# Attention stage of a one-core block kernel: the query load moved from the beginning of a unit to its middle

## The chip, the cores and the metric

The kernel runs as one program on one core of one Trainium2 chip. The metric is the device time of one execution in microseconds. Before the change three executions took 5490.38, 5492.07 and 5493.19 us; the median, 5492.07 us, is the time to compare with.

## What is computed

The reference is one transformer block on x of shape (4, 2048, 512) in fp32. What matters here is the attention half and the shared part of the feed-forward half, because both are computed in the stage that the change touches:

```
xn = layernorm(x)
q, k, v = split(xn @ Wqkv)
k, v = compress(k), compress(v)              # 2048 keys -> 512 keys
k, v = concat(null_k, k), concat(null_v, v)
dots = einsum('bhid,bhjd->bhij', q, k) * 512**-0.5, masked causally
out = softmax(dots) @ v
out = real(fft(fft(out @ W_out + b_out)))
shared = (silu(xn @ sh_gate_w) * (xn @ sh_up_w)) @ sh_down_w
routed = 64 experts, 8 per token
result = x + out + shared + routed
```

There are 4 batches, 16 heads of 32 columns, and 2048 tokens in each batch. Products of fp32 values that need the precision are made from a high and a low part, so q is held in DRAM as `q_hi` and `q_lo`.

## The kernel before, in words

The program has four stages, one after the other: a (layernorm, projections, router), b (attention and the shared feed-forward), e (the experts) and c (the transforms and the output). The change is in stage b, the function `stage_b` from line 716.

**Units.** Stage b goes through 64 units (`NU`). A unit u is one chunk of 512 queries of four heads; four consecutive units share the keys of one batch and four heads, and their position in the four is n = u % 4. A unit is cut into 12 slots. In each slot TensorE runs six matmuls of the shared feed-forward (line 1437 for gate and up, line 1459 for down) and, between them, pieces of the attention. In slots 0 to 7 of unit u it computes the scores of the **next** unit, u + 1 (`scores`, line 1364), from which VectorE takes row maxima; with the maxima of unit u it computes the transposed scores of unit u (line 1382), ScalarE exponentiates them, GpSimd masks the diagonal block, and TensorE multiplies with the values (`values`, line 1403). The first of those products of a unit stands in slot 6, whatever n is, and raises the semaphore `pv_done`. Slot 10 ends with `scores_null` (line 1388), the last reader of the unit's queries. Even units are gate units and odd units carry the down products: two units make one step of 512 rows of the feed-forward.

**Queries.** The queries lie in three buffers used in turn, `q[u % 3]`. `load_q(v)` (line 883) fills the buffer of unit v by three transfers of 256 KB on SyncE's queue, each into 32 partitions: `q_hi` twice, `q_lo` once (line 890). The buffer was last used by unit v - 3, so the load waits until `scores_null` of that unit is done (line 887). The queries of unit u + 2 are first read by `scores(u + 2, 0)`, in slot 0 of unit u + 1, behind the six feed-forward matmuls of that slot; TensorE waits there for all three transfers (line 1358).

**SyncE's queue.** All transfers of the stage but GpSimd's scatter are issued by SyncE in program order, and each wait in this order holds back everything behind it. Before the change a unit issues, in this order: `load_q(u + 2)`; at n = 0 the keys and values of the next four units (`load_kv`); in even units the store of the finished step's rows (`store_x`, 1 MB); one small table at every third unit (`load_group`); the store of the attention output of unit u - 1 (`store_att`, 256 KB, which waits for GpSimd); in even units the next rows (`load_x`, 1 MB, line 932); in odd units the transposed activations of the next step (`load_xT`, high and low part, 1 MB each, line 926). A few units also load weights of the feed-forward (`load_raw`, 512 KB a call, lines 914 and 919): unit 0 two, unit 28 two, units 30 and 31 two each. A `load_raw` waits until VectorE has split the weights that lie in its buffer.

The six matmuls at the beginning of an even unit read the activations that `load_xT` of the unit before has brought (line 1428). The lines of the issue loop before the change:

```
for u in range(NU):
    s, gate = steps(u)
    if u + 2 < NU:
        load_q(u + 2)
    if u % NCH == 0 and u // NCH + 1 < ITEMS:
        load_kv(u // NCH + 1)
```

Of the kernel before, what the change touches and what calls it, by code (L numbers as in the profile page):

```python
# [96 lines left out]
NU = ITEMS * NCH  # L97
# [618 lines left out]
def stage_b(nc, t, early):  # L716
    ctx = ExitStack()
    with ctx:
# [71 lines left out]
        pv_done = sem("pv_done")  # L790
# [41 lines left out]
        def t_null(u):  # L832
            return t_first(u + 1) - 1

        def pv_first(u):
            return sum(v % NCH + 1 for v in range(u))
# [29 lines left out]
        def steps(u):  # L866

            return u // 2, u % 2 == 0
# [13 lines left out]
        def _(sp):  # L882
            def load_q(u):
                r, g, n = u % 3, u // NCH, u % NCH
                b, c = g // DC, g % DC
                if u >= 3:
                    sp.wait_ge(t_filled, t_null(u - 3) + 1)
                lo_ = b * SEQ + n * QC
                for i, part in enumerate(("q_hi", "q_hi", "q_lo")):
                    sp.dma_start(q[r][i * DH:(i + 1) * DH, :, :].bitcast(F32),  # L890
                                 t[part][c, :, lo_:lo_ + QC].rearrange("(h r) n -> r h n", r=DH)).then_inc(q_in[r], 16)

            def load_kv(g):
                r, b, c = g % 2, g // DC, g % DC
                if g >= 2:
                    sp.wait_ge(t_filled, t_null((g - 1) * NCH - 1) + 1)
                    sp.wait_ge(pv_done, pv_first((g - 1) * NCH))
                for i, part in enumerate(("kc_hi", "kc_lo", "kc_hi")):
                    sp.dma_start(kc[r][i * DH:(i + 1) * DH, :, :].bitcast(F32),
                                 t[part][c, :, b * NC:(b + 1) * NC].rearrange("(h r) n -> r h n", r=DH))\  # L900
                        .then_inc(kv_in[r], 16)
                sp.dma_start(vc[r][:, :, :],
                             t["vc"][b * NC:(b + 1) * NC, c * P:(c + 1) * P].rearrange("(n p) d -> p n d", p=P))\
                    .then_inc(kv_in[r], 16)

            def load_raw(i):
                r = raw[i % 2]
                hf, j = i // 6, i % 6
                if i >= 2:
                    sp.wait_ge(w_lo_ready, i - 1)  # L910
                if j < HJ:
                    cols = slice(hf * HALF + j * P, hf * HALF + (j + 1) * P)
                    for a, src in enumerate((t["sh_gate"], t["sh_up"])):
                        sp.dma_start(r[:, a * DC * P:(a + 1) * DC * P].rearrange("p (k n) -> p k n", k=DC),
                                     src[:, cols].rearrange("(k p) n -> p k n", p=P)).then_inc(raw_in[i % 2], 16)
                else:
                    for a in range(2):
                        row = hf * HALF + (2 * (j - HJ) + a) * P
                        sp.dma_start(r[:, a * DIM:(a + 1) * DIM], t["sh_down"][row:row + P, :]).then_inc(raw_in[i % 2], 16)

            def load_xT(s):
                if s:
                    sp.wait_ge(u_filled, HJ * s)
                cols = slice(s % NSTEP * TB, (s % NSTEP + 1) * TB)
                for dst, src in ((xT_hi, t["xT_hi"]), (xT_lo, t["xT_lo"])):
                    sp.dma_start(dst[:, :, :].bitcast(F32), src[:, :, cols].rearrange("c p n -> p c n")).then_inc(xT_in, 16)

            def load_x(s):
                rows = slice(s % NSTEP * TB, (s % NSTEP + 1) * TB)
                if s:  # L930
                    sp.wait_ge(base_out, 16 * s)
                sp.dma_start(x[:, :, :], t["x" if s < NSTEP else "base0"][rows, :].rearrange("(i p) c -> p i c", p=P))\
                    .then_inc(x_in, 16)

            def store_x(s):
                rows = slice(s % NSTEP * TB, (s % NSTEP + 1) * TB)
                sp.wait_ge(y_emptied, TPB * (s + 1))
                sp.dma_start(t["base0"][rows, :].rearrange("(i p) c -> p i c", p=P), x[:, :, :]).then_inc(base_out, 16)

            def store_att(u):  # L940
                g, n = u // NCH, u % NCH
                b, c = g // DC, g % DC
                lo_ = b * SEQ + n * QC
                sp.wait_ge(att_ready, u + 1)
                sp.dma_start(t["attT"][c, :, lo_:lo_ + QC], att[u % 2][:, :]).then_inc(att_out[u % 2], 16)

            def load_group(g):
                r = g % 2
                if g >= 2:
                    sp.wait_ge(group_done, (g - 1) * GOPS)  # L950
                cols = slice(g * 4 * EXPERTS, (g + 1) * 4 * EXPERTS)
                sp.dma_start(pos[r][:, :, :].rearrange("p a e -> p (a e)"), t["pos"][:, cols]).then_inc(group_in[r], 16)
# [3 lines left out]
            sp.sem_inc(raw_in[0], 32)  # L956
            load_xT(0)
            load_q(1)
            load_raw(1)
            load_x(0)  # L960
# [9 lines left out]
            sp.dma_start(t["blk"].rearrange("a (p j) -> (a p) j", p=P), bexpi[:, :]).then_inc(out, 16)  # L970
            for u in range(NU):
                s, gate = steps(u)
                if u + 2 < NU:
                    load_q(u + 2)
                if u % NCH == 0 and u // NCH + 1 < ITEMS:
                    load_kv(u // NCH + 1)
                if u == 0:
                    load_raw(4)
                    load_raw(5)
                if gate and s:  # L980
                    store_x(s - 1)
                if u % GU_UNITS == 1 and 2 <= u // GU_UNITS + 1 < NG:
                    load_group(u // GU_UNITS + 1)
                if u:
                    store_att(u - 1)
                if gate and s:
                    load_x(s)
                if u == NU // 2 - 4:
                    load_raw(6)
                    load_raw(7)  # L990
                if not gate and s + 1 < 2 * NSTEP:
                    load_xT(s + 1)
                if u in (NU // 2 - 2, NU // 2 - 1):
                    load_raw(2 * u - NU + 12)
                    load_raw(2 * u - NU + 13)
            store_x(2 * NSTEP - 1)
            store_att(NU - 1)
            for r in range(2):
# [1355 lines left out]
```

## Time and profile before

| what | before |
|---|---|
| time, median of three | 5492.07 us |
| the profiled execution's own time | 5493.19 us |
| its span in the trace | 5491.4 us |
| TensorE busy in the whole span | 5376.7 us (98%) |
| stage b (768 to 2500 us), TensorE busy | 1699.27 of 1732.00 us |
| mean granted TensorE clock | 0.993 of 2.4 GHz |

The profile was taken from one execution, whose own time is 1.8 us above its span and 1.1 us above the median. In its rows PE is TensorE, PEld its weight loads, DVE VectorE, ACT ScalarE, POOL GpSimd, and SPq the issuing queue of SyncE. A busy time of TensorE counts overlapping matmuls once. In the windows a clock of 1.00 is 2.4 GHz and 0.50 is 1.2 GHz.

### The profile page before, as it was taken

The numbers are of one execution on the slowest core, as the hardware profiler recorded it, in microseconds if no ns is written. First come the engines' busy times: TensorE is split into PE (matmuls) and PEld (weight loads), VectorE is DVE, ScalarE is ACT, GpSimd is POOL, SyncE is SP. The second block draws the span as 40 slices with busy tenths as digits, with TensorE's granted clock in tenths as the row PEclk, the third lists the DMA queues.
The fourth block names the chain that finished last, engine by engine and source line by source line (L and its number), as shares of the span: only waits on it lengthen the run. The fifth ranks groups of instructions, "written<-read, shape, count | busy, mean of one in ns | idle before, by whom it ended". The sixth has DMA issues, their size and how long they took to land. (4 is left out here: it accounts for less than half of the span.)

```text
span 5491.4 us, 101177 instructions
## 1 busy us (share of the span) xinstructions
PE 5376.7 (98%) x32816; PEld 4520.7 (82%) x32816; DVE 3930.0 (72%) x7327; ACT 2582.0 (47%) x3753; POOL 3000.0 (55%) x2620
## 2 busy tenths in 40 slices
PE   8999989999999999998999999999999999999999
PEld 7888866666666666676999999999999999999886
DVE  7777757877788787776667676666666766666665
ACT  3222223333343333334666666666666666666410
POOL 1222213565566666113777777777777777777514
PEclk9999989999999999999999999999999999999999
DMA  6555454444445444443676677778797676676748
GB/s 222 180 178 180 179 166 132 118 134 124 133 133 148 122 137 123 132 122 98 133 157 111 135 146 156 154 143 184 157 224 158 134 150 138 136 155 113 172 156 290
DMA packets 475980, 832.20 MB, mean 152 GB/s; under 512 B 56212, under 2 KB 157317, under 8 KB 473134
## 3 DMA queue, kind: packets, MB, share of 16 engines
q1 hardware_dynamic: 334894, 538.05, 30.7%
q0 software_dynamic: 140928, 292.13, 29.5%
q8 instruction: 88, 1.44, 0.1%
q14 instruction: 70, 0.57, 0.0%
HBM read 499.54 MB, written 330.47 MB: 151 GB/s over the span
## 5 line engine op out<-in xcount | busy, mean ns | idle before, releaser
L1701 POOL DMA_INDIRECT mid_base<-e_rows,e_ox x556 | 1181.8, 2126 | 370.1 <-POOL e_ox L1696 265.6
L1812 DVE TENSOR_TENSOR e_wgu_lo<-e_wgu,e_wgu_hi 128x2048 fp32r<-128x2048 f32 x278 | 637.4, 2293 | 807.4 <-ACT e_wgu_hi L1735 807.4
L1689 POOL DMA_INDIRECT e_xg<-mid_xn,e_ix x556 | 619.1, 1113 | 338.7 <-POOL e_ix L1686 228.7
L1748 ACT CAST e_xT_hi<-e_ps_t 128x512 fp32r<-128x512 f32 x556 | 299.1, 590 | 954.6 <-PE e_ps_t L1878 954.6
L1025 POOL DMA_INDIRECT mid_ids<-b_pairs,b_cell x512 | 611.5, 1194 | 148.9 <-issue 147.7
L1891 PE MATMUL e_ps_g<-e_xT_hi,e_wgu_hi 128*128 128x256 f32 x2224 | 653.2, 294 | 1.7 <-issue 1.7
L1891 PE MATMUL e_ps_g<-e_xT_lo,e_wgu_hi 128*128 128x256 f32 x2224 | 630.1, 283 | 0.0
L1891 PE MATMUL e_ps_g<-e_xT_hi,e_wgu_lo 128*128 128x256 f32 x2224 | 630.0, 283 | 0.0
L1891 PE MATMUL e_ps_u<-e_xT_hi,e_wgu_lo 128*128 128x256 f32 x2224 | 629.4, 283 | 0.0
L1891 PE MATMUL e_ps_u<-e_xT_lo,e_wgu_hi 128*128 128x256 f32 x2224 | 629.4, 283 | 0.0
L1891 PE MATMUL e_ps_u<-e_xT_hi,e_wgu_hi 128*128 128x256 f32 x2224 | 629.4, 283 | 0.0
L1149 DVE CUSTOM_DVE_ANT_0 b_ps_s<-b_ps_s,ab_mask,ab_s_null 128x32 f32<-128x32 f32 (+15 forms) x1024 | 460.0, 491 | 128.5 <-PE b_ps_s L1364 123.4
L1735 ACT CAST e_wgu_hi<-e_wgu 128x2048 fp32r<-128x2048 f32 x278 | 531.7, 1912 | 22.8 <-DMA e_wgu<-in_up_w 22.8
L1903 PE MATMUL e_ps_y<-e_wd_hi,e_hT_hi 128*128 128x512 f32 x1112 | 436.2, 392 | 0.0
L1903 PE MATMUL e_ps_y<-e_wd_lo,e_hT_hi 128*128 128x512 f32 x1112 | 436.0, 392 | 0.0
L1903 PE MATMUL e_ps_y<-e_wd_hi,e_hT_lo 128*128 128x512 f32 x1112 | 433.6, 390 | 0.0
L1891 PEld LDWEIGHTS e_ps_g<-e_xT_hi,e_wgu_hi 128*128 128x128 f32 x2224 | 426.8, 192 | 2.1 <-issue 2.1
L1891 PEld LDWEIGHTS e_ps_g<-e_xT_lo,e_wgu_hi 128*128 128x128 f32 x2224 | 428.1, 192 | 0.0
L1891 PEld LDWEIGHTS e_ps_g<-e_xT_hi,e_wgu_lo 128*128 128x128 f32 x2224 | 427.2, 192 | 0.0
L1891 PEld LDWEIGHTS e_ps_u<-e_xT_hi,e_wgu_lo 128*128 128x128 f32 x2224 | 427.0, 192 | 0.0
L1891 PEld LDWEIGHTS e_ps_u<-e_xT_hi,e_wgu_hi 128*128 128x128 f32 x2224 | 427.0, 192 | 0.0
L1891 PEld LDWEIGHTS e_ps_u<-e_xT_lo,e_wgu_hi 128*128 128x128 f32 x2224 | 427.0, 192 | 0.0
(283 smaller groups left out, 13288.8 us busy)
## 6 DMA issues: line engine op xcount, KB each, us to landing
b_xT_hi<-mid_xT_hi SPq DMA_DIRECT2D x32, 1024.0 KB, 6.0
b_xT_lo<-mid_xT_lo SPq DMA_DIRECT2D x32, 1024.0 KB, 8.2
mid_base<-b_x SPq DMA_DIRECT2D x32, 1024.0 KB, 7.1
e_wgu<-in_gate_w SPq DMA_DIRECT2D x62, 512.0 KB, 5.2
e_wgu<-in_up_w SPq DMA_DIRECT2D x62, 512.0 KB, 6.7
e_wd<-in_down_w SPq DMA_DIRECT2D x62, 512.0 KB, 4.9
ec_cell<-mid_base SPq DMA_DIRECT2D x88, 256.0 KB, 5.0
b_q<-mid_q_hi SPq DMA_DIRECT2D x84, 256.0 KB
```

Of the source, the lines that this page charges most:

```text
L1025: pool.indirect_dma_start(t["ids"], bass.IndirectOffsetOnAxis(ap=cell[r][:, i:i + 1], axis=0), pairs[r][:, i, :], None).then_inc(scattered ...
L1149: dve.tensor_tensor_reduce(S[:, 0:w_], S[:, 0:w_], mask[:, NC - w_:NC], 1.0, null_of(u)[:, qt, h:h + 1], ALU.add, ALU.max, mx[:, qt, h:h + ...
L1689: pool.indirect_dma_start(xg[s][:, i, :], None, t["xn"], bass.IndirectOffsetOnAxis(ap=ix[s][:, i:i + 1], axis=0))\
L1701: pool.indirect_dma_start(t[f"base{i}"], bass.IndirectOffsetOnAxis(ap=ox[s][:, i:i + 1], axis=0), rows[s][:, i, :], None, compute_op=ALU.a ...
L1735: act.copy(wgu_hi[s][:, :], wgu[s][:, :]).then_inc(gu_hi_ready, 1)
L1748: act.copy(xT_hi[s][:, i * DC // 2 * RB:(i + 1) * DC // 2 * RB], ps_t[i][:, :]).then_inc(xT_hi_ready, 1)
L1812: dve.tensor_tensor(wgu_lo[s][:, :], wgu[s][:, :], wgu_hi[s][:, :].bitcast(F32), ALU.subtract)\
L1891: last = pe.matmul(dst[s][:, h * RB:(h + 1) * RB], w[s][:, w0:w0 + P], x[s][:, x0:x0 + RB], start=k == 0 and n == 0, stop=k == DC - 1 and ...
L1903: last = pe.matmul(ps_y[i][:, :], x[s][:, h0:h0 + P], w[s][:, h * DIM:(h + 1) * DIM], start=h == 0 and n == 0, stop=h == HC - 1 and n == 2)
```

## The change

`load_q(u + 2)` is no longer the first call in the issue loop of unit u but the last one, behind `store_att`, `load_x` or `load_xT`, and behind `load_raw` where a unit has one. The load also gets a second wait: for the first value product of unit u (slot 6), so that it is never issued ahead of the middle of the unit. The first two loads (units 0 and 1) stay where they were.

```
             def load_q(u):
                 r, g, n = u % 3, u // NCH, u % NCH
                 b, c = g // DC, g % DC
+                if u >= 2:
+                    sp.wait_ge(pv_done, pv_first(u - 2) + 1)
                 if u >= 3:
                     sp.wait_ge(t_filled, t_null(u - 3) + 1)
...
             for u in range(NU):
                 s, gate = steps(u)
-                if u + 2 < NU:
-                    load_q(u + 2)
                 if u % NCH == 0 and u // NCH + 1 < ITEMS:
                     load_kv(u // NCH + 1)
...
                 if u in (NU // 2 - 2, NU // 2 - 1):
                     load_raw(2 * u - NU + 12)
                     load_raw(2 * u - NU + 13)
+                if u + 2 < NU:
+                    load_q(u + 2)
             store_x(2 * NSTEP - 1)
```

SyncE's queue in units 29 and 30, before. `b_q1`, `b_q2` and `ab_q` are the three query buffers, so they tell the units apart: `b_q1` is for unit 31, `b_q2` for unit 32, `ab_q` for unit 33:

```order
L890 DMA b_q1<-mid_q_hi 32x4x512 x2
L890 DMA b_q1<-mid_q_lo 32x4x512
L945 DMA mid_attT<-b_att0 128x512
L926 DMA b_xT_hi<-mid_xT_hi 128x4x512
L926 DMA b_xT_lo<-mid_xT_lo 128x4x512
L890 DMA b_q2<-mid_q_hi 32x4x512 x2
L890 DMA b_q2<-mid_q_lo 32x4x512
L938 DMA mid_base0<-b_x 128x4x512
L945 DMA mid_attT<-b_att1 128x512
L932 DMA b_x<-in_x 128x4x512
L914 DMA ab_raw<-in_sh_gate 128x4x128
L914 DMA ab_raw<-in_sh_up 128x4x128
```

The same queue and units after the change (lines are two higher):

```order
L947 DMA mid_attT<-b_att0 128x512
L928 DMA b_xT_hi<-mid_xT_hi 128x4x512
L928 DMA b_xT_lo<-mid_xT_lo 128x4x512
L892 DMA b_q1<-mid_q_hi 32x4x512 x2
L892 DMA b_q1<-mid_q_lo 32x4x512
L940 DMA mid_base0<-b_x 128x4x512
L947 DMA mid_attT<-b_att1 128x512
L934 DMA b_x<-in_x 128x4x512
L916 DMA ab_raw<-in_sh_gate 128x4x128
L916 DMA ab_raw<-in_sh_up 128x4x128
L916 DMA b_raw1<-in_sh_gate 128x4x128
L916 DMA b_raw1<-in_sh_up 128x4x128
```

In unit 29 the queries for unit 31 now stand behind the two activation transfers of the same unit. In unit 30 the queries for unit 32 stand behind all twelve rows shown and are the next to be issued; before, they were issued ahead of `store_x`.

SyncE's queue in unit 0, before:

```order
L969 DMA mid_used<-b_lastp 1x3
L970 DMA mid_blk<-b_bexpi 128x3
L890 DMA b_q2<-mid_q_hi 32x4x512 x2
L890 DMA b_q2<-mid_q_lo 32x4x512
L899 DMA b_kc1<-mid_kc_hi 32x4x512
L899 DMA b_kc1<-mid_kc_lo 32x4x512
L899 DMA b_kc1<-mid_kc_hi 32x4x512
L902 DMA b_vc1<-mid_vc 128x4x128
L919 DMA ab_raw<-in_sh_down 128x512 x2
L919 DMA b_raw1<-in_sh_down 128x512 x2
```

The same after the change:

```order
L971 DMA mid_used<-b_lastp 1x3
L972 DMA mid_blk<-b_bexpi 128x3
L901 DMA b_kc1<-mid_kc_hi 32x4x512
L901 DMA b_kc1<-mid_kc_lo 32x4x512
L901 DMA b_kc1<-mid_kc_hi 32x4x512
L904 DMA b_vc1<-mid_vc 128x4x128
L921 DMA ab_raw<-in_sh_down 128x512 x2
L921 DMA b_raw1<-in_sh_down 128x512 x2
L892 DMA b_q2<-mid_q_hi 32x4x512 x2
L892 DMA b_q2<-mid_q_lo 32x4x512
```

Here the keys and the down weights of the feed-forward move ahead of the queries for unit 2.

## Rows read from the trace of the kernel before

**Rows 1.** Windows: stretch, length, busy by engine (instructions), clock, DMA share, GB/s; stage b.
```profile
768.00:2500.00 1732.00, 1699.27 (x8279) 1181.79 (x8280) 1361.89 (x3563) 655.72 (x1023) 848.53 (x831) 0.99 0.46 130
```

**Rows 2.** Waits of SyncE's queue: line, releaser, total us, times, longest us.
```profile
SPq L890 <- PE b_ps_t L1388: 527.2, 60, 10.6
```

**Rows 3.** Timeline of SyncE's queue: start us, us, issue; stage start, units 17 and 30.
```profile
769.27 0.50 SPq L926 DMA_DIRECT2D b_xT_lo<-mid_xT_lo  x1
...
1267.88 0.43 SPq L926 DMA_DIRECT2D b_xT_hi<-mid_xT_hi  x1
1268.36 0.57 SPq L926 DMA_DIRECT2D b_xT_lo<-mid_xT_lo  x1
...
1632.32 0.43 SPq L890 DMA_DIRECT2D ab_q<-mid_q_lo  x1
```

**Rows 4.** Timeline of TensorE: start us, us, matmul, [idle before, releaser]; the places spoken of.
```profile
781.40 0.45 PE L1364 MATMUL b_ps_s<-ab_kc,b_q 96*128 96x160 f32 x2 [0.59 <-DMA b_q<-mid_q_lo]
...
818.27 0.77 PE L1437 MATMUL b_ps_f<-b_xT_hi,b_wgu_hi 128*128 128x512 f32 x1 [4.24 <-DVE b_gated L1197]
...
1253.91 0.43 PE L1364 MATMUL b_ps_s<-ab_kc,ab_q 96*128 96x288 f32 x2
...
1267.52 1.06 PE L1403 MATMUL b_ps_o<-b_p_diag,ab_vc 128*32 128x512 f32 x8
...
1277.69 0.39 PE L1437 MATMUL b_ps_f<-b_xT_hi,b_wgu_hi 128*128 128x512 f32 x1
...
1279.06 0.55 PE L1364 MATMUL b_ps_s<-ab_kc,b_q 96*128 96x416 f32 x2
...
1291.90 0.49 PE L1364 MATMUL b_ps_s<-ab_kc,b_q 96*128 96x480 f32 x1 [0.16 <-DVE b_mx L1149]
...
1577.57 0.43 PE L1364 MATMUL b_ps_s<-b_kc,ab_q 96*128 96x288 f32 x2
...
1632.65 0.29 PE L1364 MATMUL b_ps_s<-ab_kc,b_q 96*128 96x32 f32 x2
...
1662.22 0.35 PE L1364 MATMUL b_ps_s<-ab_kc,ab_q 96*128 96x160 f32 x2
```

**Rows 5.** Issues: count, KB, us to landing; whole trace twice, then units 0, 49, 30.
```profile
b_xT_lo<-mid_xT_lo SPq DMA_DIRECT2D x32, 1024.0 KB, 8.2
ab_q<-mid_q_lo SPq DMA_DIRECT2D x21, 256.0 KB, 4.8
...
b_xT_lo<-mid_xT_lo SPq DMA_DIRECT2D x1, 1024.0 KB, 8.3
...
b_xT_lo<-mid_xT_lo SPq DMA_DIRECT2D x1, 1024.0 KB, 8.9
...
ab_q<-mid_q_lo SPq DMA_DIRECT2D x1, 256.0 KB, 6.3
```

**Rows 6.** Windows of 1 us each, columns as in rows 1.
```profile
775.00:776.00 1.00, 0.73 (x2) 0.55 (x2) 0.70 (x5) 0.00 (x0) 0.00 (x0) 0.50 1.05 395
...
778.00:779.00 1.00, 0.97 (x3) 0.81 (x3) 0.97 (x2) 0.90 (x1) 0.00 (x0) 0.50 1.07 215
...
817.00:818.00 1.00, 0.00 (x0) 0.00 (x0) 1.00 (x2) 0.98 (x1) 0.00 (x0) 0.98 0.13 29
...
821.00:822.00 1.00, 1.00 (x6) 0.91 (x5) 0.55 (x3) 0.15 (x1) 0.00 (x0) 0.81 0.00 0
...
1248.00:1249.00 1.00, 1.00 (x6) 0.82 (x5) 0.12 (x1) 0.00 (x0) 0.85 (x1) 1.00 0.05 4
...
1275.00:1276.00 1.00, 1.00 (x9) 0.82 (x7) 0.16 (x1) 0.00 (x0) 0.69 (x2) 1.00 0.50 165
...
1575.00:1576.00 1.00, 1.00 (x6) 0.79 (x6) 0.00 (x0) 1.00 (x1) 0.69 (x2) 1.00 0.16 35
...
1658.00:1659.00 1.00, 1.00 (x7) 0.83 (x6) 0.13 (x1) 0.77 (x1) 0.96 (x1) 1.00 0.83 289
```

**Rows 7.** Timeline of ScalarE, unit 0, columns as in rows 4.
```profile
813.49 1.05 ACT L1049 CAST b_wd_hi<-ab_raw 128x1024 fp32r<-128x1024 f32 x1 [3.65 <-DMA ab_raw<-in_sh_down]
```

More of the change, by code:

```diff
@@ L885, in load_q @@
                 b, c = g // DC, g % DC
+                if u >= 2:
+                    sp.wait_ge(pv_done, pv_first(u - 2) + 1)
                 if u >= 3:
@@ L972, in _ @@
                 s, gate = steps(u)
-                if u + 2 < NU:
-                    load_q(u + 2)
                 if u % NCH == 0 and u // NCH + 1 < ITEMS:
@@ L995, in _ @@
                     load_raw(2 * u - NU + 13)
+                if u + 2 < NU:
+                    load_q(u + 2)
             store_x(2 * NSTEP - 1)
```

## The prediction, made before the changed kernel was run

> **What bounds the kernel now.** I read the windows of the attention stage first. TensorE is busy for 1699 of its 1732 us at a granted clock of 0.99 of 2.4 GHz [rows 1], so an edit of SyncE's order is worth only what it adds to or takes from TensorE's 33 us of idle time here. Next, SyncE's own waits: `load_q` waits 527 us in 60 pieces for the last reader of its buffer [rows 2]. That large number costs nothing, because SyncE issues early and nothing behind these waits is late for TensorE. Then the two ends that decide: when a load is issued in the queue [rows 3], and when TensorE needs it [rows 4]. Today the queries of unit u + 2 are issued in the first microseconds of unit u and read one whole unit (some 27 us) later. After the change the room is half a unit, less what stands ahead in the queue.
>
> **How long the queries take in a queue.** Alone, the low part lands 4.8 us after its issue (median) [rows 5], and its issue starts about 0.9 us behind the first of the three, so 5.7 us in all. Behind other transfers there is one place in the trace that has the order of the change: at the start of the stage the queries for unit 1 are issued right behind both activation parts [rows 3]. The low activation part, issued at 769.27, landed 8.3 us later [rows 5], at 777.6; TensorE waited for the queries until 781.40, the only wait for queries in the stage [rows 4]. So they come 3.8 us behind the activations. The one-us windows say the same: while activations flow the core moves 395 GB/s, then, with the queries, 215 GB/s [rows 6], and 0.79 MB at 215 GB/s take 3.7 us. The change from one rate to the other is a step, not a mixture, so I take the queue as served in order. I use 3.7 us.
>
> The page "SBUF — State Buffer" of the Trainium skill (The DMA setup-cost knee) fits a transfer by about 2 us and its bytes at 436 GB/s. By this the three would add only 1.8 us, and would be in time below. The row of 215 GB/s speaks against it for these 32-partition transfers; the same page's table by partitions (Door 1: The DMA port swizzle) has about 218 GB/s as the limit for 32 partitions, which the trace agrees with.
>
> **The change part by part.**
>
> *Removed from the beginning of a unit:* three issues (1.2 us of SyncE) and a wait, 527 us in sum. Hidden: `store_x` behind it waits for VectorE's last sum, and `store_att` for GpSimd, in the same unit as before. Worth 0.
>
> *Added wait.* The first value product of unit 17 starts at 1267.52 and ends at 1268.58 [rows 4]; the issue of the activations ends at 1268.93 [rows 3]. So the new wait is over when SyncE comes to it. Behind it on the queue stand only the calls of the next unit, which have later conditions of their own. Worth 0.
>
> *Odd units with n = 1 (16 of them, u = 1, 5, ..., 61).* Unit 17 stands for all; in the 16 the distance from the issue of the high activation part to the first score of the next unit is 11.2 us within 0.1. Issue at 1267.88, low part at 1268.36 [rows 3], landing 8.2 us later (median of 32) [rows 5]: 8.7 us after the first issue. The queries add 3.7: 12.4. The need is at 1279.06 [rows 4], 11.2 after. **TensorE waits 1.2 us in each, 19.2 us in all.** Bounds for one wait: below 0 (queries at the rate of the activations, 2.0 us, land at 10.7), above 3.2 (the full 5.7 us of a lone load behind the landing). I take the place with the same order, since it is the nearest row. The wait is lost whole: VectorE's row maxima need the same scores, so it is held as long, and the later idle time of TensorE in such a unit that could give some back is only 0.16 us (1291.90) [rows 4].
>
> *Odd units with n = 3 (16).* They run more attention work behind the same issue; the distance to the need is 15.4 us against the same 12.4. Covered by 3 us. If the cover were gone, the price would be as at n = 1.
>
> *Even units (32).* Only 1.3 MB stands ahead. In unit 16 this traffic has ended at 1248.0 [rows 6]. A landing is seen about 1.0 us after the end of its traffic (unit 17: 1276.6 against about 1275.5) [rows 3, 5, 6], so the queries land at 1248.0 + 1.0 + 3.7 = 1252.7, and the need is at 1253.91 [rows 4]: covered by 1.2 us. At n = 2 the room is 2.7 us larger. Worth 0, the thinnest cover of the change.
>
> *Unit 28 (even, with two weight loads).* Their traffic ends at about 1575.1 [rows 6]; the queries land at 1575.1 + 1.0 + 3.7 = 1579.8, and the need is at 1577.57 [rows 4]: **2.2 us**.
>
> *Unit 30.* Its second weight load waits for VectorE's split late in the unit, and holds the queries for unit 32 behind it. Before, the queries for unit 33 happen to stand in just this place of the queue: their last issue is at 1632.32 [rows 3] and lands 6.3 us later [rows 5], at 1638.6. Unit 32's queries take that place, and are needed at 1632.65 [rows 4]: **6.0 us**. Such an idle time also costs clock: after the 4.24 us that end at 818.27 [rows 4] the granted clock had fallen to 1.2 GHz just before 818 and was back at about 821.4 [rows 6], so 3.1 us ran at half speed, 1.6 us lost. For the longer idle time here I take 2: 8.0 us together.
>
> *Unit 31 (n = 3 with weights).* Weights end at about 1659 [rows 6], queries land at 1663.7, need at 1662.22 [rows 4]: **1.5 us**.
>
> *Unit 0, the gain.* The down weights now go ahead of the queries for unit 2, so they land up to 3.7 us earlier. ScalarE waits 3.65 us for them [rows 7], and the chain from there ends in TensorE's idle time of 4.24 us at 818.27 [rows 4], with the half-speed 1.6 us behind. Between 0 and 5.8 us; I take **4 us back**, nearer the upper end because this landing was the last thing ScalarE waited for, but not all, since the next weights and the tanh are next on its queue.
>
> **Sum:** 19.2 + 2.2 + 8.0 + 1.5 - 4 = 26.9 us. The profiled execution took 5493.2 us and would take 5520.1; the median before is 1.1 us lower, so I forecast **5519 us**, 0.5% slower.
>
> **Rivals.**
>
> *A: in time, no change.* The point is the rate of the queries in the 16 units with n = 1: below 2.5 us behind the activations there is no wait. At 395 GB/s they need 2.0: nothing in the 16 units, 0.5 in unit 28, 6.0 - 1.7 + 1.6 = 5.9 in unit 30, 0 in unit 31, minus 4: +2.4, 5494 us, not slower by what can be measured. For it: transfers of several kinds can fill each other's gaps, and engines run idle at the end of the activations. Against it: the 215 GB/s window and the wait at 781.40. The skill's fit above would give this. 10%.
>
> *B: the queue is shared, not served in order.* Then activations and queries both land at 12.4 us, and the activations are needed first, at 1277.69 [rows 4], 9.8 us after the issue: 2.6 us in each of the 16 units, 41.6 in place of 19.2: +49, 5541 us. For it: the slowest of the activations (8.9 us) [rows 5] shows that there is some disturbance. Against it: the step in the rates at the stage's start. 8%.
>
> *C: each wait also costs clock.* 16 times 1.6 us more: 5545 us. Against it: no row shows a fall after an idle time as short as 1.2 us; the one I price came behind 4.24 us. 4%.
>
> *D: faster.* Unit 0 at its full 5.8 us, all else hidden: 5486 us, still within what counts as no change; for more there is no row. 2%.
>
> My forecast has the rest, 76%.
>
> **How the numbers follow.** A measurement of this kernel can tell about 0.2% (11 us) from no change. Low end of the forecast: 0.5 us in each of the 16 units (8), 1 + 6 + 0 elsewhere, minus 5: about +10. High end: the activations always at their slowest, 8.9 us, so 1.9 us in each (30), 3 + 9 + 3, minus 0: +45. The range takes this and rival B: 5500 to 5541 us. Outside it remain A, C and D, with 16%. Slower: forecast, B, C, less 3% for the forecast's lowest end: 0.85. Same: A, this end and part of D: 0.13. Faster: 0.02.
>
> **What would show it.** Right: in units 2, 6, ..., 62 TensorE's first score matmul is idle for about 1.2 us until a query transfer, with the distance from the activation issue at 12.4 us in place of 11.2; one wait of about 6 us near the middle of the stage with a fall of the clock behind it; two of 1.5 to 2.2 us around it; the landing of the activations unchanged at 8 to 9 us; less idle time in unit 0; the stage some 27 us longer than 1732, the other stages as before. Wrong: no waits on query transfers at n = 1 (A), waits on activations (B), the clock below 1.00 behind each wait (C), or waits in even units, whose cover of 1.2 us I may have read too kindly.

## The result and the profile after the change

The changed kernel takes 5540.04 us (median; 5528.99 to 5542.64) against 5491.38 us of the kernel before beside it (5488.32 to 5493.19): a ratio of 1.0086, with a 95% interval of 1.0075 to 1.0098. It is slower by 48.7 us. The direction and the range of the forecast hold (5500 to 5541), the range by one microsecond only: three of the seven executions lie above it, and its upper end had been set by a rival. The sum of the forecast's terms, 26.9 us, is little more than half of what was measured.

Stage b is taken here from the first score matmul of the stage to SyncE's issue of `e_blk<-mid_blk`, the first transfer of the next stage. It lasts 1762.2 us before and 1804.2 us after: **+42.0 us**. What follows it in the span takes 2960.4 and 2966.9 us. In the ten kernels of this study that part lies anywhere between 2956 and 2967 us, with the change at the upper end and no order by the edit, so I count these 6.5 us as variation between executions. The lower end of the interval, 41 us, allows that.

The window of stage b after, which answers to [rows 1]; it holds the same numbers of instructions on TensorE and VectorE:

```profile
768.00:2543.00 1775.00, 1711.23 (x8279) 1182.38 (x8280) 1367.14 (x3563) 655.98 (x1024) 849.87 (x831) 0.99 0.45 127
```

TensorE was idle for 33 us here before; now it is idle for 64 us. Its busy time has grown too, by 12 us, with the same instructions. The first is waiting; the second is partly clock, and the rest of it is not taken apart. The waits of TensorE after the change (line, releaser, total us, times, longest us):

```profile
PE b_ps_s L1366 <- DMA b_q<-mid_q_lo: 17.4, 12, 5.9
PE b_ps_s L1366 <- DMA ab_q<-mid_q_lo: 10.2, 8, 3.2
PE b_ps_f L1439 <- DMA b_xT_lo<-mid_xT_lo: 5.8, 7, 1.6
...
PE b_ps_f L1439 <- DVE b_gated L1199: 2.4, 2, 1.6
```

27.6 us go to queries in 20 places: the one at the stage's start (0.2, [rows 4] had 0.6), 16 at n = 1, and units 28, 30 and 31. That is the list of the prediction. The third line is new and was not forecast: seven waits on the activations themselves. Of the fourth line, 1.63 us stand at the end of unit 0, where 4.24 us stood before [rows 4]: that is the gain of unit 0. The places one by one, from TensorE's timeline (start us, us, matmul, [idle before, releaser]):

```profile
815.30 0.47 PE L1439 MATMUL b_ps_f<-b_xT_hi,b_wgu_hi 128*128 128x512 f32 x1 [1.63 <-DVE b_gated L1199]
...
1063.98 0.64 PE L1366 MATMUL b_ps_s<-ab_kc,b_q 96*128 96x416 f32 x2 [2.05 <-DMA b_q<-mid_q_lo]
...
1283.60 0.39 PE L1439 MATMUL b_ps_f<-b_xT_lo,b_wgu_hi 128*128 128x512 f32 x1
1283.83 0.39 PE L1439 MATMUL b_ps_f<-b_xT_hi,b_wgu_lo 128*128 128x512 f32 x1
1285.51 0.65 PE L1366 MATMUL b_ps_s<-ab_kc,b_q 96*128 96x416 f32 x2 [1.30 <-DMA b_q<-mid_q_lo]
...
1590.12 0.40 PE L1366 MATMUL b_ps_s<-b_kc,ab_q 96*128 96x288 f32 x1 [3.21 <-DMA ab_q<-mid_q_lo]
...
1654.48 0.40 PE L1366 MATMUL b_ps_s<-ab_kc,b_q 96*128 96x32 f32 x1 [5.87 <-DMA b_q<-mid_q_lo]
...
1688.19 0.34 PE L1366 MATMUL b_ps_s<-ab_kc,ab_q 96*128 96x160 f32 x1 [1.58 <-DMA ab_q<-mid_q_lo]
...
1960.99 0.50 PE L1439 MATMUL b_ps_f<-b_xT_hi,b_wgu_hi 128*128 128x512 f32 x1 [1.58 <-DMA b_xT_lo<-mid_xT_lo]
...
1963.24 0.46 PE L1366 MATMUL b_ps_s<-ab_kc,b_q 96*128 96x416 f32 x1 [0.59 <-DMA b_q<-mid_q_lo]
```

Four things are to be read here. Unit 0 waits 1.63 instead of 4.24 us. Unit 17, the forecast's example, waits 1.30 us; the queue's part of it is that the scores come 12.7 us after the first activation issue (1272.80), where 12.4 was forecast. A wait costs a little more than its length: the matmuls before it start 0.23 us apart and last 0.39, so without the wait the score would have started at 1284.06, and 1.45 us are lost. And in unit 41 (1960.99) TensorE waits twice, first for the activations, then for the queries behind them. SyncE's queue in units 17 and 41 (start us, us, issue):

```profile
1272.80 0.43 SPq L928 DMA_DIRECT2D b_xT_hi<-mid_xT_hi  x1
...
1949.06 0.34 SPq L947 DMA_DIRECT2D mid_attT<-b_att  x1
1949.45 0.43 SPq L928 DMA_DIRECT2D b_xT_hi<-mid_xT_hi  x1
1949.93 0.57 SPq L928 DMA_DIRECT2D b_xT_lo<-mid_xT_lo  x1
1950.60 1.16 SPq L892 DMA_DIRECT2D b_q<-mid_q_hi  x2
1951.80 0.53 SPq L892 DMA_DIRECT2D b_q<-mid_q_lo  x1
```

In unit 41 the low activation part is issued ahead of the queries and is still not there 11.06 us later, though nothing more stood just ahead of it than before the change: its other half and the store of the attention output (256 KB). Before, it landed 8.2 us after its issue, 8.9 in unit 49 [rows 5]. The trace also records when each transfer's 16 landing signals came, for units in which TensorE did not wait as well. By these records the low part landed 9.55 us after the beginning of its issue in the mean of the 31 odd units (7.87 to 11.02), where it had been 8.34 before (7.88 to 8.94). It is late in general, then, and not in seven units alone; that the queries behind it do this is tested below. In unit 41 fifteen of the 16 signals had come after 8.94 us and the last after 11.02. The one-microsecond windows (columns as in [rows 1]: the last three are clock, DMA share, GB/s) at a clock fall, in unit 17 and in unit 41:

```profile
1064.00:1065.00 1.00, 1.00 (x4) 0.65 (x4) 0.53 (x1) 0.10 (x1) 0.70 (x2) 1.00 0.99 301
1065.00:1066.00 1.00, 1.00 (x9) 0.16 (x8) 1.00 (x5) 0.98 (x2) 0.89 (x2) 0.82 0.79 264
1066.00:1067.00 1.00, 1.00 (x6) 0.57 (x3) 0.95 (x2) 0.00 (x0) 0.93 (x2) 0.50 0.06 11
...
1068.00:1069.00 1.00, 1.00 (x3) 0.78 (x3) 0.00 (x0) 0.00 (x0) 0.00 (x0) 0.50 0.03 8
1069.00:1070.00 1.00, 1.00 (x6) 0.84 (x5) 0.54 (x1) 0.11 (x1) 0.00 (x0) 0.97 0.00 0
...
1281.00:1282.00 1.00, 1.00 (x7) 0.83 (x5) 0.00 (x0) 0.73 (x1) 0.70 (x2) 1.00 1.07 199
1282.00:1283.00 1.00, 1.00 (x6) 0.83 (x5) 0.11 (x1) 1.00 (x1) 0.69 (x2) 1.00 1.09 217
...
1956.00:1957.00 1.00, 1.00 (x6) 0.81 (x6) 0.69 (x1) 0.00 (x0) 0.79 (x1) 1.00 1.07 398
1957.00:1958.00 1.00, 1.00 (x8) 0.86 (x7) 0.00 (x0) 0.17 (x1) 0.90 (x1) 1.00 1.15 234
1958.00:1959.00 1.00, 1.00 (x6) 0.81 (x5) 0.00 (x0) 1.00 (x1) 0.69 (x2) 1.00 1.12 171
```

Queries move at about 200 GB/s and activations at about 400, as before the change [rows 6]. In unit 41 the rate falls to that of the queries from 1957 on, but TensorE sees the activations only at 1960.99. And at 1065 the clock falls from 2.4 to 1.2 GHz although TensorE is running again: it had waited 2.05 us, until 1063.98. From 800 us on, and without the fall at the stage's end that every kernel here has, the clock fell three times in this execution: here, at 1591 behind the 3.21 us of unit 28, and from 1652 to 1659 in and behind the 5.87 us of unit 30. Before, it fell once in this stretch, at 818 in unit 0, and that fall is gone. (In the stage's first 30 us the clock is at 1.2 GHz for 19 us or more in every one of the ten kernels.) With one minus the granted clock summed over such windows, a short fall takes 1.7 us and the long one 3.4.

Where the 42.0 us lie can be read unit by unit, from the first feed-forward matmul of each unit (72 of them make a unit) to that of the next. Units 0 and 1 together are 5.1 us shorter than before. Units 29, 31 and 32, which read the queries that units 28, 30 and 31 load, are 15.5 us longer. The 16 units with n = 2, where the queries loaded at n = 1 are read, are 24.3 us longer, and the units with n = 1 ahead of them (but 1 and 29) 7.3 us; both together make 31.6 us. No other unit differs by more than 0.1 us.

### The profile page after: what moved, and what is told of

The parts are those of the page before. It is cut to its first block and busy times, and to the rows that moved or that the text cites. A ratio compares the mean times of both kernels' runs of the same rounds, so it can differ in the third digit from the quotient of the medians.

```text
span 5540.7 us, 101238 instructions
## 1 busy us (share of the span) xinstructions
PE 5386.8 (97%) x32816; PEld 4520.5 (82%) x32816; DVE 3938.7 (71%) x7327; ACT 2588.3 (47%) x3753; POOL 3007.1 (54%) x2620
## 5 line engine op out<-in xcount | busy, mean ns | idle before, releaser
L1439 PE MATMUL b_ps_f<-b_xT_hi,b_wgu_hi 128*128 128x512 f32 x1024 | 422.4, 412 | 8.4 <-DMA b_xT_lo<-mid_xT_lo 5.8
```

What stands on the lines that cost most here:

```text
L1439: last = pe.matmul(dst[:, :], wt[:, j, a, k, :], xt[:, k, :], start=k == 0 and n == 0, stop=k == DC - 1 and n == 2)
```

## The experiments

**Theory** after the result: the 42 us are the late queries, above all in the 16 units with n = 1; the 1.2 us for each are too small there, since the transfers hold each other up and some waits cost clock. **Rivals:** the units with weight loads cost more than forecast; the wait for the value product costs something; the queue's order as such (not what stands ahead in bytes) does it.

### The n = 1 units alone put back

In units with n = 1 the queries are issued first again; everywhere else as in the change.

```
+                early = u % NCH == 1
+                if u + 2 < NU and early:
+                    load_q(u + 2, True)
...
-                if u + 2 < NU:
+                if u + 2 < NU and not early:
                     load_q(u + 2)
```

(`load_q(v, True)` leaves out the new wait.)

> The changed kernel, but the odd units with n = 1 issue their query load at the beginning of the unit again, without the new wait. By my theory (what stands ahead of the queries in the queue makes them late in just these 16 units) the waits at n = 1 go and with them the 26 us that the 16 units grew by in the stage; the time is about 5513 us (changed kernel 5540, before 5491). By the rival (traffic in the middle of a unit slows the whole stage, whatever stands ahead of it) 16 of 62 loads give back a quarter of 49 us: about 5528.

Measured: 5505.75 us (5496.25 to 5507.95) against 5489.0, ratio 1.0032 (1.0021 to 1.0043). Stage b is 8.8 us longer than before. All waits on queries that are left, from TensorE's waits:

```profile
PE b_ps_s L1369 <- DMA ab_q<-mid_q_lo: 6.4, 2, 4.6
PE b_ps_s L1369 <- DMA b_q<-mid_q_lo: 6.4, 2, 5.6
```

They are units 28, 30 and 31, and 0.80 us in unit 32. No wait on activations is left. So the 16 units are worth about 42.0 - 8.8 = 33.2 us of the stage, and the waits on activations belong to them as well. This is a difference of single executions: here the n = 1 units are 3.3 us shorter than before, though no wait on transfers stood there before. The medians over the kernel before give 48.7 - 16.8 = 31.9 us, the unit lengths of the change 31.6.

### The units with weight loads alone put back

The same edit with `early = u in (28, 30, 31)`.

> The changed kernel, but units 28, 30 and 31, which also load weights, issue their query load at the beginning of the unit. By my theory this takes away the waits of 3.2, 5.9 and 1.6 us and the two falls of the clock behind the first two, 15 us in all: about 5525 us. By the rival three loads of 62 give back 2 us: about 5538.

Measured: 5525.86 us (5523.74 to 5532.52), ratio 1.0074 (1.0057 to 1.0091); stage b is 30.8 us longer than before. The three waits are gone, those at n = 1 stay (19.5 us on queries in 16 places, 7.8 us on activations in 8). The difference of the two stages, 42.0 - 30.8 = 11.2 us, comes near the forecast of 2.2 + 8.0 + 1.5 = 11.7, but by chance: the waits at n = 1 happen to be 4.8 us longer in this execution than in that of the change (27.3 against 22.5). Units 29, 31 and 32 themselves are 15.5 us longer than before in the change and 1.1 us longer here. The three waits in the change are 10.7 us, and the lowered clock in and behind them is 5.1.

### The queries behind the store, but ahead of the activations

```
                 if u:
                     store_att(u - 1)
+                if u + 2 < NU:
+                    load_q(u + 2)
                 if gate and s:
                     load_x(s)
...
-                if u + 2 < NU:
-                    load_q(u + 2)
```

The wait for the value product stays. If it is the lateness of the queries that costs, this should cure it; if it is bytes ahead in the queue, the activations are now the ones that come late.

> The changed kernel with the same wait for the middle of the unit, but the queries go ahead of load_x and load_xT (behind store_att). By my theory the activations now come 3.7 us later, 12.4 us after the place of their issue before, where they are needed after 9.8: 2.6 us of wait in each of the 16 units with n = 1 in place of about 1.6, no wait in units 28, 30, 31, unit 0 as in the changed kernel: 16 x 2.9 - 5 = +41, about 5533 us, with waits on activations and none on queries. If not the order but the lateness of the queries alone counted, the waits at n = 1 would be gone: about 5487 us.

Measured: 5555.81 us (5551.46 to 5560.63), ratio 1.0126 (1.0109 to 1.0143). The wait has changed sides, as expected (TensorE's waits, all of stage b on transfers):

```profile
PE b_ps_f L1439 <- DMA b_xT_lo<-mid_xT_lo: 46.7, 19, 3.8
...
PE b_ps_s L1366 <- DMA b_q<-mid_q_lo: 0.5, 1, 0.5
```

But it is 23 us slower than I expected. What I had not priced is the clock: it fell in 12 of these units. One of them, in TensorE's timeline:

```profile
1405.69 0.79 PE L1439 MATMUL b_ps_f<-b_xT_hi,b_wgu_hi 128*128 128x512 f32 x1 [3.19 <-DMA b_xT_lo<-mid_xT_lo]
1406.28 0.63 PE L1439 MATMUL b_ps_f<-b_xT_lo,b_wgu_hi 128*128 128x512 f32 x1
1406.71 0.63 PE L1439 MATMUL b_ps_f<-b_xT_hi,b_wgu_lo 128*128 128x512 f32 x1
```

Matmuls that lasted 0.39 us last 0.63. The windows lose 22.1 us in this way, against 1.7 before. The length of a wait alone does not decide it: waits of 2.89 us (1519) and 2.96 us (1749) had no fall behind them.

### The change without the new wait

```
-                if u >= 2:
-                    sp.wait_ge(pv_done, pv_first(u - 2) + 1)
```

> The changed kernel without the new wait for the first value product; the load stays the last call of the unit. By my theory the wait is over when SyncE comes to it, so nothing changes: 5540 us within 6. If the wait held the queue back, the waits at n = 1 get shorter by that amount: below 5530.

Measured: 5534.54 us (5534.32 to 5537.81), ratio 1.0087 (1.007 to 1.0104), like the change itself. The new wait is worth nothing that can be measured. TensorE waits 30.1 us on queries and 6.0 on activations here; falls of the clock stand behind waits of 1.68, 1.80 and 1.88 us. The issues view of this trace has the landing of the activations, late by 1.3 us in the median against the 8.2 us of [rows 5] (count, KB, us to landing):

```profile
b_xT_lo<-mid_xT_lo SPq DMA_DIRECT2D x32, 1024.0 KB, 9.5
```

### The queries ahead of the store

They stand behind `load_kv`, `store_x` and `load_group`, but ahead of `store_att`, which holds SyncE until GpSimd is done; without the new wait.

```
+                if u + 2 < NU:
+                    load_q(u + 2)
                 if u:
                     store_att(u - 1)
...
-                if u + 2 < NU:
-                    load_q(u + 2)
```

> The load stands behind load_kv, store_x and load_group but ahead of store_att, and has no new wait, so SyncE still issues it in the first half of the unit (in unit 0 behind the down weights). By my theory no wait on queries is left in units 1 to 62 and unit 0 keeps its gain of 4.8 us: about 5486 us (before 5489 to 5491), 0.1% faster. By the rival that a place behind other transfers costs by itself: some share of 49 us, above 5500.

Measured: 5485.54 us (5482.9 to 5492.39) against 5488.68 (5484.41 to 5498.02), ratio 0.9993 (0.9984 to 1.0002). No wait on queries is left, and the whole loss is gone. So a place behind other transfers does not cost by itself. The loss comes where the queries are issued only after `store_att` lets go, in one stretch with the activations.

### Unit 0 alone

The kernel before, with only the queries of unit 2 moved behind the down weights.

```
-                if u + 2 < NU:
+                if u and u + 2 < NU:
                     load_q(u + 2)
...
                     load_raw(5)
+                    load_q(2)
```

> The kernel before, with the one load of unit 0 moved behind that unit's two weight loads; all others as before. By my theory ScalarE's wait of 3.65 us for the down weights goes and the stage gets 4.8 us shorter, the clock stays up at 818: about 5486 us. By the rival (TensorE then waits for something else in unit 0) the stage gets shorter by less than 2 us.

Measured: 5486.73 us (5481.54 to 5490.2), ratio 0.9993 (0.9984 to 1.0002). The time does not resolve a gain of this size. The trace has it: the idle time in unit 0 that was 4.24 us [rows 4] is 0.99, and the clock does not fall there. Stage b is 2.5 us shorter; units 0 and 1 are so by 4.7 us (5.1 in the change), and other units, where nothing was changed, take 2 us back. From TensorE's timeline:

```profile
814.85 0.47 PE L1438 MATMUL b_ps_f<-b_xT_hi,b_wgu_hi 128*128 128x512 f32 x1 [0.99 <-DVE b_gated L1198]
```

### More bytes ahead of the queries

The change, with another 128 KB into 16 partitions that nothing reads, issued ahead of each `load_q`. SyncE also waits for the last such transfer before it issues the next, which is not shown here. The computation is the same.

```
+                    sp.dma_start(kc[1][KM:KM + 16, :, :].bitcast(F32),
+                                 t["q_hi"][0, 0:64, 0:QC].rearrange("(h r) n -> r h n", r=16)).then_inc(more_in, 16)
                     load_q(u + 2)
```

> The changed kernel with one more transfer of 128 KB into 16 otherwise unused partitions ahead of every query load; nothing reads it. By my theory it takes about 1.2 us of the queue (half the rate of 32 partitions), so the waits at n = 1 get 1.2 us longer, which is 19 us, and most of them now also cost clock, as waits of 1.5 us and more did in the runs before (1.7 us each): up to 27 more; units 28, 30, 31 give 4. About 5575 us (changed kernel 5535 to 5540). By the rival that only the lateness of the issue counts: 5545 at most.

Measured: 5569.77 us (5555.15 to 5577.65), ratio 1.0141 (1.0123 to 1.016). TensorE's waits on transfers:

```profile
PE b_ps_s L1372 <- DMA b_q<-mid_q_lo: 27.3, 17, 6.7
PE b_ps_s L1372 <- DMA ab_q<-mid_q_lo: 17.5, 8, 4.2
PE b_ps_f L1445 <- DMA b_xT_lo<-mid_xT_lo: 9.0, 12, 1.6
```

The added bytes stand behind the activations and ahead of the queries, and both come later. By the landing records the queries at n = 1 land 14.0 us after the first activation issue in place of 12.9, and the low part 9.9 us after its own issue in place of 9.55. Five even units wait too now, 0.18 to 0.49 us: the cover of 1.2 us that the forecast gave them was there, and is used up.

### The activations landed first

In odd units SyncE waits for the landing of the activations before it issues the queries, so that nothing runs behind the activations.

```
+                if not gate and s + 1 < 2 * NSTEP:
+                    sp.wait_ge(xT_in, 32 * (s + 2))
                 if u + 2 < NU:
                     load_q(u + 2)
```

If it is the queries' own traffic that makes the activations late, the waits on activations must vanish here, and those on queries must grow to a lone load's length.

> The changed kernel, but in odd units SyncE waits until both activation parts have landed before it issues the queries. If the queries behind them are what made the activations late in 6 to 8 units (waits of 0.3 to 1.9 us on activations), these waits go to zero. If one slow DMA engine does it without them, they stay at 4 to 8 us in all. The queries come 8.9 + 5.7 = 14.6 us after the first issue in place of 12.4: waits of 3.4 us at n = 1, each with a fall of the clock (1.7): the stage grows by some 85 us over before and the time is about 5585 us.

Measured: 5584.32 us (5573.93 and 5594.72), ratio 1.0169 (1.0148 to 1.0191). TensorE's waits, all on transfers in stage b:

```profile
PE b_ps_s L1368 <- DMA b_q<-mid_q_lo: 38.4, 12, 5.6
PE b_ps_s L1368 <- DMA ab_q<-mid_q_lo: 24.8, 8, 3.8
```

There is none on activations. SyncE now waits for the low part itself:

```profile
SPq L892 <- DMA b_xT_lo<-mid_xT_lo: 224.5, 31, 8.4
```

These waits begin 0.6 to 3.1 us after the low part's issue began, so their mean is not the landing time. By the landing records it is 8.42 us after the beginning of the issue, in the mean of the 31 units, and 9.04 at the most: as before the change (8.34 and 8.94), while the change has 9.55 and 11.02. The run with n = 1 put back has both cases in one execution: 8.40 us at n = 1, where no queries are behind, and 9.49 at n = 3, where they are. The seven low parts for which TensorE waited in the change were seen 9.9 to 11.1 us after the beginning of their issue, all later than the slowest here. The queries in turn, from SyncE's timeline of one unit,

```profile
1981.45 0.57 SPq L928 DMA_DIRECT2D b_xT_lo<-mid_xT_lo  x1
1990.45 0.80 SPq L892 DMA_DIRECT2D b_q<-mid_q_hi  x2
```

and TensorE's,

```profile
1996.15 0.64 PE L1368 MATMUL b_ps_s<-ab_kc,b_q 96*128 96x416 f32 x2 [3.85 <-DMA b_q<-mid_q_lo]
```

take 5.7 us alone, which is the figure of the prediction for a lone load; the 16 waits at n = 1 are 3.3 us in the mean, just over the prediction's upper bound of 3.2. The profiled execution is the longer of the two.

### The account of stage b

All of one profiled execution each, in us: TensorE's waits on transfers, its waits on `b_gated` (mostly unit 0; 0.9 us before and 0.8 in the change are in unit 30), what the lowered clock took (windows as above, from 800 us on, without the fall at the stage's end), and the stage against the kernel before.

| kernel | waits on transfers | on b_gated | lost to the clock | stage b |
|---|---|---|---|---|
| before | 0.6 | 5.1 | 1.7 | 1762.2 |
| the change | 33.4 | 2.4 | 6.8 | +42.0 |
| n = 1 put back | 12.8 | 2.2 | 5.1 | +8.8 |
| weights' units put back | 27.3 | 1.6 | 3.4 | +30.8 |
| ahead of the activations | 47.2 | 2.0 | 22.1 | +66.0 |
| without the new wait | 36.1 | 1.8 | 12.0 | +46.4 |
| ahead of the store | 0 | 2.2 | 0 | -4.5 |
| unit 0 alone | 0 | 1.8 | 0 | -2.5 |
| more bytes ahead | 53.8 | 2.3 | 17.0 | +72.4 |
| activations landed first | 63.2 | 1.8 | 46.0 | +98.8 |

The sum of the three columns against their sum before gives the last one within 7 us in each row (the change: 42.6 - 7.4 = 35.2 of 42.0). What stays over is partly the refill after each wait, some 0.2 us. In two rows the columns come to more than the stage grew by. With n = 1 put back it is 4 us, 3.3 of them the shorter n = 1 units named above. With the activations landed first it is 5 us; a low clock is counted there also while TensorE stands idle and loses nothing by it (0.8 us from 1765 to 1767). The rest is not taken apart.

## Why the prediction was right in direction and short in size

**Right.** The places: the 16 units with n = 1, units 28, 30 and 31, and no other. Units with n = 3 and the even units without weights kept their length to about 0.1 us, where they follow no wait. The reading that 527 us of SyncE's waiting [rows 2] are worth nothing: that line is gone, `store_att` and `store_x` wait longer in its place (1157 and 144 us, before 915 and 33), and no time was gained. The new wait: 0. The waits in unit 30, 5.87 us against 6.0, and in unit 31, 1.58 against 1.5. Unit 0: -4 forecast, -5.1 in the profile of the change and -4.7 in the run with it alone (units 0 and 1).

That the time lies within the range is in part luck. The terms that were meant to make it come to 26.9 us; the range reached up to 5541 for the activations at their slowest and for rival B, and a part of B came about.

**Short: the term of 19.2 us for the units with n = 1.** It measured 31.6 us by the unit lengths (33.2 and 31.9 by the run that puts them back). The step behind it was "I take the queue as served in order", with the landing of the activations unchanged, 8.7 us after the first issue, and the queries 3.7 us on top. The rate of some 200 GB/s was right, and so was the one place at the stage's start from which the step was read: there the low part lands at 777.59 and the last of the queries at 781.36. It does not hold for the 16 units. By the landing records the activations land 10.0 us after the first issue there, 1.3 us later than assumed, and the queries 2.8 us behind them in place of 3.7. The two misses partly cancel, so that the sum is nearer than its parts: the scores start 12.2 to 13.8 us after the first issue, 12.9 in the mean, where 12.4 was forecast, and 1.7 us are lost in each unit in place of 1.2 (27.6 us for the 16). In seven of them TensorE waits for the activations first. That is a part of rival B, in fewer units and with 0.3 to 1.6 us in place of its 2.6. These are 8.4 of the 12.4 us that are missing in this term. One fall of the clock behind the wait of 2.05 us makes 1.7 more; some 2.3 us I cannot place.

**Short: the units with weight loads.** 11.7 us were forecast, and units 29, 31 and 32 grew by 15.5. Unit 28 waits 3.21 us in place of 2.2 and has a fall of the clock behind it that was not forecast (1.7 us); the fall in unit 30 takes 3.4 us in place of 2. With 12.4 us at n = 1, 3.8 here and 1.1 us more gain in unit 0, the 15.1 us between 26.9 and 42.0 have their terms, though 2.3 of them no cause.

The Trainium skill, page "DMA: Bandwidth & Descriptors", section "Two DMAs through the same engine are not ordered", says that within one queue of one DMA engine descriptors start in order but are pipelined, and that the finish of a later one does not mean that an earlier one has written. The trace agrees as far as it goes: in unit 41 the activations, issued first, were seen landed 11.1 us after their issue, while the windows show the rate of the queries from some 3 us before that on. Which DMA engine is late, and why, it does not show. The step in the rates, which I took as proof of an order of landings, is thus no proof of one.

**Short: the clock.** Rival C had it that each wait costs clock, and "no row shows a fall after an idle time as short as 1.2 us". For the common wait of 1 us that held: no fall stands behind one of them in the change. But unit 28 (3.2 us) and unit 9 (2.05 us) had one each, where the forecast had one in unit 30 alone. In the experiments, where the waits are longer, the clock becomes a main term: 22 us with 3 us waits on activations, 46 us with 3.3 us waits on queries.

**Rival A** fell with every wait on queries. By the fit on the page "SBUF — State Buffer" of the Trainium skill (The DMA setup-cost knee), an estimate of 1.8 us for the three, the queries would have been in time. The windows at 199 and 217 GB/s decide against it for these transfers, and agree with the limit of about 218 GB/s that the same page's section on Door 1 (The DMA port swizzle) has for 32 partitions.

The best kernels of the study are the two that keep the gain of unit 0 and none of the waits, at 5485.5 and 5486.7 us against 5488.7: a gain of some 0.05% that the times do not resolve; the traces show it in units 0 and 1.

## What to carry to other kernels

The slack of a prefetch is counted from when its transfer gets through the queue, with all bytes ahead of it at the rate that such transfers have (here about 400 GB/s into 128 partitions, 200 into 32), to the instruction that needs it. How long the issuing engine waited for its buffer said nothing about it here: 527 us of such waiting were worth nothing. Moving a load right behind others also made those others late, by 1.2 us in the mean, so the need of what stands ahead is to be checked as well. On an engine that is busy for 98% of the time a wait of 2 or 3 us cost its length and often 1.7 us of clock on top.

## What the runs showed of the hardware that was not expected

- A transfer issued later on the same queue delays one issued earlier. The low activation part landed 9.55 us after its issue in the mean, and 11.02 at the most, with queries right behind it; 8.34 and 8.94 before the change, and 8.42 and 9.04 where the queries were held until the landing (31 transfers each).
- TensorE's clock fell to 1.2 GHz behind waits of 1.5 us (in the run with the weights' units put back, at 2389), 1.7 to 1.9 us and 2.05 us, when the engine was already running again, and did not fall behind others of 2.9 us. Nothing here shows which waits are followed by a fall.
